# Field-pair products: loads in rounds of five blocks, three 32 KB product slots

## The diff under test

Block 0 is loaded alone; blocks 1 to 15 form three rounds of five. Within a round, partition p holds five consecutive rows of the batch. A round's A is one load of 5 MB, its B one load or two adjacent ones. Round 0 is loaded ahead of all stores; a later round's B is issued before the last block of the round ahead, its A after that block's fifth store. Products are made four fields at a time into three slots of 32 KB per partition (4 MB), so there are 128 stores and not 257. W is loaded in one piece and transposed before anything else, through the projection banks. All loops but ScalarE's are unrolled.

```diff
-    IN_SLOTS = 2
-    TRIPS = BLOCKS // IN_SLOTS
+    ROUNDS = 3
+    ROUND = (BLOCKS - 1) // ROUNDS
...
-    FIELDS = 2
-    OUT_SLOTS = 8
-    CHUNK = FIELDS * FE
+    OUT_SLOTS = 3
+    CHUNK = GROUP * FE
+    B_SLOTS = ROUND + 1
...
+    a_round = A[P:BATCH].rearrange("(t p s) f e -> t p s (f e)", t=ROUNDS, s=ROUND)
+    b_round = B[P:BATCH].rearrange("(t p s) f e -> t p s (f e)", t=ROUNDS, s=ROUND)
+    out_round = out[P:BATCH].rearrange("(t p s) (c r) e -> t s c p (r e)", t=ROUNDS, s=ROUND, c=GROUPS)
+    def b_slot(block):
+        return (block + ROUND) % B_SLOTS
...
+            def load_a_round(t):
+                sp.dma_start(a_in[:, 0:ROUND, :], a_round[t]).then_inc(a_loaded, 16)
+
+            def load_b_round(t):
+                first = b_slot(1 + t * ROUND)
+                high = min(ROUND, B_SLOTS - first)
+                sp.dma_start(b_in[:, first:first + high, :], b_round[t][:, 0:high, :]).then_inc(b_high_loaded, 16)
+                if high < ROUND:
+                    sp.dma_start(b_in[:, 0:ROUND - high, :], b_round[t][:, high:ROUND, :]).then_inc(b_low_loaded, 16)
...
+            sp.dma_start(w_in, w_dram).then_inc(w_loaded, 16)
+            sp.dma_start(a_in[:, ROUND, :], a_first).then_inc(a_first_loaded, 16)
+            sp.dma_start(b_in[:, b_slot(0), :], b_first).then_inc(b_first_loaded, 16)
+            load_a_round(0)
+            load_b_round(0)
+            for k in range(TOTAL):
+                store(k)
+                n, c = k // GROUPS, k % GROUPS
+                t = (n - 1) // ROUND + 1
+                if n >= 1 and t < ROUNDS:
+                    if (n - 1) % ROUND == ROUND - 2 and c == GROUPS - 1:
+                        load_b_round(t)
+                    if (n - 1) % ROUND == ROUND - 1 and c == GROUPS - PROJ_SLOTS:
+                        sp.wait_ge(a_transposed, (n + 1) * GROUPS)
+                        load_a_round(t)
...
+            for i in range(W_BANKS):
+                for j in range(W_PER_BANK):
+                    r = i * W_PER_BANK + j
+                    last = nc.tensor.transpose(proj[i][0:E, j * P:(j + 1) * P], w_in[:, r * E:(r + 1) * E], ident[:])
+                last.then_inc(w_transposed, 1)
...
+                dve.wait_ge(projected, k + 1)
+                if k >= OUT_SLOTS:
+                    dve.wait_ge(stored[k % OUT_SLOTS], 16 * (k // OUT_SLOTS))
...
+                nc.vector.tensor_tensor(o, p_group, b_all, ALU.mult).then_inc(multiplied, 1)
```

More of the change, by code:

```diff
@@ L59, in bass_field_pair_products @@
         ident = sb("ident", [P, P])
[L60 to L63, removed]
+        w_t = sb("w_t", [E, F * E])
         a_t = sb("a_t", [E, 2, GROUP * P])
+        a_in = sb("a_in", [P, ROUND + 1, FE])
+        b_in = sb("b_in", [P, B_SLOTS, FE])
         products = sb("products", [P, OUT_SLOTS, CHUNK])
-        w_psum = [pb(f"w_psum{i}", [E, BANK]) for i in range(2)]
+        w_in = products[:, OUT_SLOTS - 1, 0:W_ROWS * E]
         t_psum = [pb(f"t_psum{i}", [E, BANK]) for i in range(2)]
@@ L72, in bass_field_pair_products @@
         ident_ready = sem("ident_ready")
-        w_first_loaded = sem("w_first_loaded")
-        w_rest_loaded = sem("w_rest_loaded")
+        w_loaded = sem("w_loaded")
         a_first_loaded = sem("a_first_loaded")
         b_first_loaded = sem("b_first_loaded")
-        a_loaded = [sem(f"a_loaded{s}") for s in range(IN_SLOTS)]
-        b_loaded = [sem(f"b_loaded{s}") for s in range(IN_SLOTS)]
+        a_loaded = sem("a_loaded")
+        b_low_loaded = sem("b_low_loaded")
+        b_high_loaded = sem("b_high_loaded")
         w_transposed = sem("w_transposed")
@@ L84, in bass_field_pair_products @@
         multiplied = sem("multiplied")
-        first_field_multiplied = sem("first_field_multiplied")
-        first_field_stored = sem("first_field_stored")
         stored = [sem(f"stored{s}") for s in range(OUT_SLOTS)]
@@ L100, in _ @@
         def _(sp):
[L101 to L124, removed]
@@ L128, in _ @@
[L128 to L133, removed]
@@ new lines, in load_b_round, with store @@
+            def load_b_round(t):
[4 more added lines that the diff above has]
+                    sp.dma_start(b_in[:, 0:ROUND - high, :], b_round[t][:, high:ROUND, :]).then_inc(b_low_loaded, 16)
+            def store(k):
+                n, c = k // GROUPS, k % GROUPS
+                if n == 0:
+                    dst = out_first[c]
+                else:
+                    dst = out_round[(n - 1) // ROUND, (n - 1) % ROUND, c]
+                sp.wait_ge(multiplied, k + 1)
+                sp.dma_start(dst, products[:, k % OUT_SLOTS, :]).then_inc(stored[k % OUT_SLOTS], 16)
@@ L143, in _, with copy_a @@
             for s in range(OUT_SLOTS):
-                sp.wait_ge(stored[s], 16 * (BLOCKS * CHUNKS // OUT_SLOTS))
+                sp.wait_ge(stored[s], 16 * len(range(s, TOTAL, OUT_SLOTS)))
         @block.scalar
         def _(act):
[L148 to L155, removed]
+            def copy_a(k, parity, first):
@@ L156, in group @@
                 act.wait_ge(a_transposed, k + 1)
-                if not first or g >= 2:
+                if not first:
                     act.wait_ge(projected, k - 1)
[L159 to L166, removed]
@@ L167, in _ @@
-            with act.Fori(1, TRIPS) as t:
-                trip(t, False)
+                nc.scalar.copy(a_t[:, parity, :], t_psum[parity][:]).then_inc(a_copied, 1)
+            for i in range(W_BANKS):
+                act.wait_ge(w_transposed, i + 1)
+                nc.scalar.copy(
+                    w_t[:].rearrange("e (m r) -> e r m", r=W_ROWS)[:, i * W_PER_BANK:(i + 1) * W_PER_BANK, :],
+                    proj[i][0:E, :].rearrange("e (r m) -> e r m", r=W_PER_BANK),
+                ).then_inc(w_copied, 1)
@@ L170, in _, with transpose_group @@
+            for k in range(GROUPS):
+                copy_a(k, k % 2, k < 2)
+            with act.Fori(1, BLOCKS) as n:
+                for g in range(GROUPS):
+                    copy_a(n * GROUPS + g, g % 2, False)
         @block.tensor
         def _(pe):
[L174 to L185, removed]
+            def transpose_group(slot, g):
@@ L189, in transpose_group @@
                     last = nc.tensor.transpose(t_psum[g % 2][:, q * P:(q + 1) * P],
-                                               a_in[:, s, col:col + E], ident[:])
+                                               a_in[:, slot, col:col + E], ident[:])
                 last.then_inc(a_transposed, 1)
             def project_group(k, g, first):
-                if first:
-                    pe.wait_ge(w_copied, g + 1)
                 pe.wait_ge(a_copied, k + 1)
-                if not first or g >= PROJ_SLOTS:
-                    pe.wait_ge(multiplied, (k + 1 - PROJ_SLOTS) * GROUP_CHUNKS)
+                if not first:
+                    pe.wait_ge(multiplied, k + 1 - PROJ_SLOTS)
@@ L200, in project_group @@
                 for q in range(GROUP):
+                    f = g * GROUP + q
                     last = nc.tensor.matmul(proj[g % PROJ_SLOTS][:, q * E:(q + 1) * E],
                                             a_t[:, g % 2, q * P:(q + 1) * P],
-                                            w_t[:, g * GROUP + q, :], start=True, stop=True)
+                                            w_t[:, f * E:(f + 1) * E], start=True, stop=True)
                 last.then_inc(projected, 1)
[L206 to L213, removed]
@@ L215, in _ @@
-            pe.wait_ge(ident_ready, 1)
[L216 to L219, removed]
+            pe.wait_ge(ident_ready, 1)
+            pe.wait_ge(w_loaded, 16)
+            for i in range(W_BANKS):
+                for j in range(W_PER_BANK):
+                    r = i * W_PER_BANK + j
+                    last = nc.tensor.transpose(proj[i][0:E, j * P:(j + 1) * P], w_in[:, r * E:(r + 1) * E], ident[:])
+                last.then_inc(w_transposed, 1)
@@ new lines, in _ @@
+            pe.wait_ge(a_first_loaded, 16)
+            for g in range(GROUPS):
+                transpose_group(ROUND, g)
+                if g == 0:
+                    pe.wait_ge(w_copied, W_BANKS)
+                project_group(g, g, g < PROJ_SLOTS)
+            for n in range(1, BLOCKS):
+                s = (n - 1) % ROUND
+                if s == 0:
+                    pe.wait_ge(a_loaded, (n - 1) // ROUND * 16 + 16)
+                for g in range(GROUPS):
+                    transpose_group(s, g)
+                    project_group(n * GROUPS + g, g, False)
@@ L221, in _ @@
         @block.vector
         def _(dve):
-            def trip(t, first_trip):
-                for s in range(IN_SLOTS):
-                    n = t * IN_SLOTS + s
-                    if first_trip and s == 0:
-                        dve.wait_ge(b_first_loaded, 16)
-                    dve.wait_ge(b_loaded[s], t * 16 + 16)
-                    b_all = b_in[:, s, :].rearrange("p (r f e) -> p r f e", r=1, e=E).to_broadcast([P, FIELDS, F, E])
-                    for c in range(CHUNKS):
```

(42 more changed lines are left out.)

19 lines of the change are left out of this document (10 added, 9 removed).

## What the kernel has to compute

```python
proj = jnp.einsum('bfe,fde->bfd', inputs_A, W)
B_, F_, E_ = inputs_A.shape
p = proj[:, :, None, :] * inputs_B[:, None, :, :]
return p.reshape(B_, F_ * F_, E_)
```

## Where the time went without the edit

| | |
|---|---|
| time, median of 3 (lowest to highest) | 1358.42 us (1357.39 to 1360.64) |
| the profiled execution's span | 1354.7 us |
| VectorE busy | 1129.5 us, 83% |
| TensorE matmul busy | 381.2 us, 28% |
| ScalarE busy | 78.5 us, 6% |
| DMA | 42968 packets, 571.07 MB, mean 422 GB/s |
| HBM | 34.08 MB read, 536.87 MB written |
| chain that ended last | DMA 77%, VectorE 17%, issue 2% |

### Its profile

How to read it: one execution, slowest core, us unless ns; L and a number is a source line. 1 busy time by engine, 2 the same in 40 slices (tenths; PEclk the granted TensorE clock), 3 DMA queues, 4 the chain that set the end, 5 groups by cost and what they waited for, 6 DMA issues and landing times.

```text
span 1354.7 us, 5238 instructions
## 1 busy us (share of the span) xinstructions
PE 381.2 (28%) x1552; PEld 298.1 (22%) x1552; DVE 1129.5 (83%) x257; ACT 78.5 (6%) x137; POOL 0.7 (0%) x6
## 2 busy tenths in 40 slices
PE   6333322323223232232222322223222332223200
PEld 4222212212222122222222222222222222222200
DVE  7999979879798897988979789797897978979980
ACT  2100000000000000000000000000000000000000
POOL 0000000000000000000000000000000000000000
DMA  9999999999999999999999999999999999999996
GB/s 375 432 402 430 430 426 431 418 432 431 421 430 417 431 431 424 432 417 432 431 421 432 415 432 429 425 432 413 432 429 427 432 414 433 427 425 431 432 431 278
DMA packets 42968, 571.07 MB, mean 422 GB/s; under 512 B 4688, under 2 KB 5840, under 8 KB 6224
## 3 DMA queue, kind: packets, MB, share of 16 engines
q1 hardware_dynamic: 42960, 570.97, 99.6%
HBM read 34.08 MB, written 536.87 MB: 421 GB/s over the span
## 4 chain that ended last, share of the span: by engine, by line
DMA 77%; DVE 17%; issue 2%; PE 0%; SPq 0%; ACT 0%; DVEq 0%
DMA out_dram<-products 77%; DVE products L248 17%; DMA w_in<-in_L_rec_W_dram 0%; PE proj L201 0%; DVE products L246 0%; SPq L118 0%; PE t_psum L189 0%; PE w_psum L181 0%; ACT a_t L159 0%; SPq L129 0%; DVEq L233 0%; DVEq L236 0%
## 5 line engine op out<-in xcount | busy, mean ns | idle before, releaser
L248 DVE TENSOR_TENSOR products<-proj,b_in 128x4096 f32<-128x4096 f32 (+1 forms) x256 | 1127.3, 4415 | 180.3 <-DMA out_dram<-products 180.1
L201 PE MATMUL proj<-w_t,a_t 64*128 64x64 f32 x1024 | 250.7, 423 | 893.4 <-DVE products L248 889.0
L201 PEld LDWEIGHTS proj<-w_t,a_t 64*128 64x128 f32 x1024 | 227.6, 325 | 950.7 <-DVE products L248 758.4
L159 ACT COPY a_t<-t_psum 64x512 f32<-64x512 f32 x128 | 74.1, 579 | 1170.5 <-PE t_psum L189 1170.5
L189 PE MATMUL t_psum<-ident,a_in 128*64 128x128 f32 x512 | 135.7, 418 | 1.6 <-DMA a_in<-in_r_inputs_A_dram 1.6
L189 PEld LDWEIGHTS t_psum<-ident,a_in 128*64 128x64 f32 x512 | 69.0, 158 | 26.4 <-DMA a_in<-in_r_inputs_A_dram 2.0
L246 DVE TENSOR_TENSOR products<-proj,b_in 128x2048 f32<-128x2048 f32 x1 | 2.3, 2292 | 10.0 <-PE proj L201 10.0
L181 PE MATMUL w_psum<-ident,w_in 128*64 128x128 f32 x16 | 5.0, 417 | 6.8 <-DMA w_in<-in_L_rec_W_dram 6.8
L152 ACT COPY w_t<-w_psum 64x256 f32<-64x256 f32 x8 | 3.1, 384 | 25.1 <-PE w_psum L181 25.1
L181 PEld LDWEIGHTS w_psum<-ident,w_in 128*64 128x64 f32 x16 | 1.5, 142 | 7.6 <-issue 5.7
L152 ACT ACT_TABLE_LOAD x1 | 1.3, 1283 | 0.7 <-PEq L266 0.7
## 6 DMA issues: line engine op xcount, KB each, us to landing
out_dram<-products SPq DMA_DIRECT2D x255, 2048.0 KB, 34.6
a_in<-in_r_inputs_A_dram SPq DMA_DIRECT2D x15, 1024.0 KB, 36.9
b_in<-in_r_inputs_B_dram SPq DMA_DIRECT2D x15, 1024.0 KB, 39.1
out_dram<-products SPq DMA_DIRECT2D x2, 1024.0 KB, 8.3
b_in<-in_r_inputs_B_dram SPq DMA_DIRECT2D x2, 512.0 KB, 5.1
a_in<-in_r_inputs_A_dram SPq DMA_DIRECT2D x1, 896.0 KB, 10.0
w_in<-in_L_rec_W_dram SPq DMA_DIRECT2D x1, 448.0 KB, 8.3
a_in<-in_r_inputs_A_dram SPq DMA_DIRECT2D x1, 128.0 KB, 4.3
```

Source lines behind the costliest of these rows:

```text
L159: nc.scalar.copy(a_t[:, g % 2, :], t_psum[g % 2][:]).then_inc(a_copied, 1)
L201: last = nc.tensor.matmul(proj[g % PROJ_SLOTS][:, q * E:(q + 1) * E], a_t[:, g % 2, q * P:(q + 1) * P], w_t[:, g * GROUP + q, :], start=Tr ...
L248: nc.vector.tensor_tensor(o[:, r0:FIELDS], p_chunk[:, r0:FIELDS], b_all[:, r0:FIELDS], ALU.mult).then_inc(multiplied, 1)
```

## Timing with the edit

| | before | after |
|---|---|---|
| time, median (lowest to highest) | 1358.59 us (1357.39 to 1360.64, 4 runs) | 1335.01 us (1334.93 to 1335.39, 4 runs) |
| span of the profiled execution | 1354.7 us | 1333.3 us |

The account below looks back on a forecast made before the run. The DMA queue, its transfers filling 99.6% of sixteen engines' span, was taken as the bound. Saving 9 us at load switches and 1 us at the start gave 1358.4 - 10 = 1348 us, range 1338 to 1362.

Parts of the forecast that it names:

- The bytes stay the same, so only rate and gaps can change: DMA queue: 571.07 MB at the 431 GB/s of stores alone need 1325 us of the 1354.7 us span, leaving 29.7.
- 14 switches between stores and loads at about 1 us each become 4, 9 us saved: Prefetches among the stores: 13.3 us lost at 14 one-block prefetches; four bursts at about 1 us each save 9 us.
- At the start 1 us is saved of the 4.4 that the first slice holds: Kernel start: the first round's loads keep the queue fed while W is transposed, saving an estimated 1 us of 4.4.
- The tail, in which few engines still run, is left as it is: Kernel end: the last slice (278 GB/s) holds 12.0 us of loss, none of it counted as saved.
- The strongest way to the other side: Tail and slots: three slots leave about 7 us of slack, engines ahead run dry, 1368 us; slower by over 0.2% given 0.16.
- The rival by which the loss goes by bytes read: Prefetches: loss follows bytes read, not switches, so only the start gains, 1357 us; within 0.2% given 0.12.
- VectorE and TensorE stay hidden: Products and A: two queued stores give 19 us of work against VectorE's about 12; PE's new A lands ahead of need.

## Review

### Why the prediction was wrong: larger store packets had no term in the sum

The prediction was 1348 us (1338 to 1362), 10 us faster; measured were 1335.0 against 1358.6, 23.6 us faster. The direction and the bound (the DMA queue) held; the size did not. In what follows an interlude is a place in the stream of stores at which loads stand, and the lag is the time by which the slowest of the 16 DMA engines lands its part of a store after the median one. Undoing the change part by part gives, in medians:

| part of the change | us | from the runs |
|---|---|---|
| stores of 4 MB in 32 KB packets, not of 2 MB in 16 KB packets | 9.2 | 1344.2 to 1335.0 |
| loads of blocks 2 to 5 moved ahead of all stores | 6.8 (3.5 to 6.9) | 1354.1 (1350.8 to 1354.1) to 1347.3 |
| loads of blocks 6 to 15 in two rounds of bursts, not ten pairs | 3.1 | 1347.3 to 1344.2 |
| the rest (W up front, row mapping, unrolling, slots), not taken apart | 4.5 | 1358.6 to 1354.1, an interval of 0 to 8 us |

The main cause is thus double: fewer and larger store packets (9.2 us) and loads gathered out of the stores' way (9.9 us in medians, 6.6 by the fastest execution of the second line).

The parts depend on what stands beside them. Large stores were worth 9.2 us beside loads in rounds, 10.3 beside loads of one block (1347.3 to 1337.0) and 6.7 in the kernel before (1358.7 to 1352.0). Rounds in place of ten pairs were worth 3.1 us with small stores and 2.0 with large ones.

- **"The bytes stay the same, so only rate and gaps can change", with 431 GB/s as the rate of stores.** This is the step that failed: one rate was taken for both kernels, and the larger stores had no term in the sum. With 16 KB slots put back, all else changed, the kernel took 1344.2 us, 9.2 more. In the trace a packet of 16 KB takes 611 ns and one of 32 KB 1213 ns, not 1222, which leaves a fixed 9 ns for each packet; the 4-byte packet per engine and transfer takes 9 ns too. The change has 1024 packets of data and 128 of 4 bytes fewer on each engine: an estimate of 10.4 us. The median engine in fact ended 11 us sooner than with small slots and the slowest 9, so that the 9.2 agree with 1024 x 9 ns only by chance to the decimal. A stretch of stores alone ran at 433 GB/s with large packets and at 427 with small ones. The 431 was not the plain rate of small ones either: without its prefetches the kernel before stored at 427. In the Trainium skill, "DMA: Bandwidth & Descriptors", section "Where 436 GB/s comes from", the ceiling of the 16 ports is put at 435.2 GB/s; the 433 that this trace shows over 100 us stay just under it, while single slices of 33 us read up to 438. The section "Why small descriptors are slow (HBM only)" of the same page speaks of a fixed overhead of about 3 cycles for each packet and calls combining worth it only for those of up to 256 bytes; here the fixed part was 9 ns, and at 16 KB it was still worth 0.7% of the time, so the measurement decides.
- **14 switches between stores and loads at about 1 us each become 4, 9 us saved.** The price of one came out right in the kernel before: without its 14 prefetches it took 1276.4 us, 82.1 less, where the bytes explain 68.1 at 431 GB/s. The way to it was partly luck. The two stretches read for it lost 1.2 and 2.2 us, which would be 17 to 31 us for all 14; the price used was what remained, 13.3 us, after the tail's 12.0 had been set aside. Without the prefetches both the dips and nearly all of the tail went, but the stores ran at 427 and not at 431, and the two errors offset each other. The saving is near too, by another sum. Moving four of them to the front saved 6.8 us in medians, 3.5 in the fastest execution: by the rate of the first 34 us (365 GB/s without the front loads, 390 with them) 2 us are start time filled, and the rest, 1.5 to 5 us, is left for the four interludes. Gathering the other ten into two rounds gave only 3.1 us, as a burst has a price too: with small slots a block with a round's loads takes 105.3 us against 78.4 without, 26.9 for 10.5 MB whose bytes need 24.3. With large stores such a block took 103.6 and 102.2 us against 78.0, an excess of 1.3 us and of nothing. The number of switches is not the whole price: six more of them cost the kernel after 2.0 us, 0.3 each.
- **At the start 1 us is saved of the 4.4 that the first slice holds.** Too small: block 0 ends at 113.4 us and not 96.2, though 8.4 MB more, 19.5 us at 431 GB/s, have been loaded; that is 2.3 us gained.
- **The tail, in which few engines still run, is left as it is.** It shrank: the last slice holds 6.4 us of loss in place of 12.0. The error lies in reading the tail as a cost of its own beside the interludes. Without prefetches the kernel before has nearly no tail, and the slowest engine lands 0.6 us behind the median one, not 14.4: the lag comes with the interludes. With four product slots and not eight the lag fell to 8.1 us and the time stayed at 1358.45; with stores of 32 KB packets in the kernel before it was 15.5 us, and the kernel was 6.7 us faster. The slowest engine sets the end; what the others do after they are done is worth nothing.
- **The strongest way to the other side, engines ahead running dry with a shallow queue, 1368 us.** It did not come about. Four slots of 16 KB, 8 MB in all, in the kernel before changed nothing (ratio 0.9998, 0.9988 to 1.0008), although engines that were ahead did idle (in its last third a block took the median engine 84.8 us, not 83.3): they idle at no one's cost. The rival by which the loss goes by bytes read, 1357 us, falls too: with the same bytes read and the same stores, gathering the loads alone saved 3.1 us by the rounds and 3.5 to 6.9 us by the front.
- **VectorE and TensorE stay hidden.** Right: a product takes 8.69 us, VectorE idles 200 of 1333 us, and 14 us of that at a time behind a burst, while the queue stays full.

What stays open: why an interlude costs a few engines more than the others, always the same few or not; why stores between two loads run at 431 GB/s and without any loads at 427; and what the last 4.5 us are made of, as the run that bears on them scattered between 1350.8 and 1354.1 us. Something among these last parts also bears on the lag: with the same 14 one-block prefetches it ended at 14.4 us in the kernel before and at 5.6 us with the changed row mapping, W up front, unrolled loops and six small slots. The row mapping was put back only together with the rounds, where it was worth 0.65 us.

### What to carry to other kernels

A flat rate near the ceiling is still made of packets: divide the time of a packet into bytes and a fixed part before calling the rate fixed, and try larger contiguous pieces per partition; from 16 to 32 KB they were worth 0.5 to 0.8% here. Give a 2 MB pair of loads among the stores a price beside its bytes (0.3 to 1.0 us here, by the layout around it), and put as many as fit ahead of the first store, where the queue has nothing else to do. Where 16 engines share a transfer, the slowest engine's work is the time: a long thin tail is a sign of uneven loss earlier on, not a cost to be added to it.

### What the hardware showed beside this

The granted clock of TensorE had no effect on the time of this kernel, since TensorE is not what it waits for; but it did set the pace of the matmuls, and the profile of the kernel before does not give it rightly. The profile has 1.00 of full speed (2.4 GHz) all along in the kernel before, and in the kernel after 1.00 until 10.7 us, then 0.50 (1.2 GHz) for the rest; the engine had been at work from 4.5 us on, with a pause of 1.6 us, before it fell. The main group of matmuls, first before and then after:

```profile
L201 PE MATMUL proj<-w_t,a_t 64*128 64x64 f32 x1024 | 250.7, 423 | 893.4 <-DVE products L248 889.0
```

```profile
L169 PE MATMUL proj<-w_t,a_t 64*128 64x64 f32 x1024 | 247.3, 420 | 813.7 <-DVE products L217 804.0
```

Means of 423 and 420 ns look as if the clock did not matter. The first eight of this group in the kernel before, and then the first eight and the next eight in the kernel after, on either side of its fall (start, us), say otherwise:

```profile
7.96 1.94 PE L201 MATMUL proj<-w_t,a_t 64*128 64x64 f32 x8 [0.76 <-ACT a_t L159]
```

```profile
9.77 1.12 PE L169 MATMUL proj<-w_t,a_t 64*128 64x64 f32 x8 [1.58 <-ACT a_t L139]
...
12.55 1.97 PE L169 MATMUL proj<-w_t,a_t 64*128 64x64 f32 x8 [0.67 <-ACT a_t L139]
```

At 1.00 eight matmuls took the kernel after 1.12 us, at 0.50 they took 1.97. In the kernel before they took 1.94 us although the profile has 1.00 there, and the later ones keep that pace: by its matmuls it ran at the lower level throughout. The first matmuls of the kernel after, from 4.5 to 7.2 us, keep that pace too (one every 213 ns, against one every 110 ns from 7.3 us on), so there the upper level held only from about 7.3 to 10.7 us. Among the executions of the kernel after, one whose mean clock is given as 1.00 had a span of 1333.6 us and three at 0.504 had 1333.1 to 1333.3. A clock of 1.00 that holds for a whole execution is thus to be checked against the time of a few matmuls before it is believed.
